# Attention with a routed mixture of experts: token rows that carry 32 expert weights, another routing order for the last block, and earlier loads of the first expert pairs

## The diff under test

- A row carries 32 weights (zero for the experts that the token didn't choose) instead of six, and grows from 276 to 302 values. The router makes them with one multiplication of scores and selection, and one by the reciprocal of their sum. The comparisons over 4 x 6 x 32 values (`hot`, `picked`) and their reduction go; their memory stays as scratch. The weights are ready in `router_slots`, no longer in the next `norm_out`.
- `pick_rows` loads four expert numbers into registers of VectorE and copies each tile's column of weights at the register's address; the destination is still taken by comparison, on half the width.
- GpSimd ties six scatters to each tile step from step 10 on (11 before), so that 48 instead of 54 are left for the loop with a pause after each scatter.
- The routing of block 7 comes ahead of products and additions of the shared expert, and `down` can be issued in halves.
- The first three pairs are loaded once the up products of block 3 are done (`s_up` at 16), the others still at 20.

```diff
-R_ID, R_W, R_TO, R_BASE, ROW = D, D + TOPK, D + 2 * TOPK, D + 3 * TOPK, D + 3 * TOPK + 2
+R_ID, R_W, R_TO, R_BASE, ROW = D, D + TOPK, D + TOPK + NE, D + 2 * TOPK + NE, D + 2 * TOPK + NE + 2
...
-        hot = sb("hot", [P, TB, TOPK, NE], F32)
-        picked = sb("picked", [P, TB, TOPK, NE], F32)
-        relu = [hot[:, :, :, :].rearrange("p t k e -> p (t k e)")[:, 0:256], x_n1[:, 0, :]]
-        xt_early = [picked[:, :, :, :].rearrange("p t k e -> p (t k e)")[:, 0:512],
-                    hot[:, :, :, :].rearrange("p t k e -> p (t k e)")[:, 256:768]]
+        scratch = [sb(f"scratch_{i}", [P, n], F32) for i, n in enumerate((768, 512))]
+        relu = [scratch[0][:, 0:256], x_n1[:, 0, :]]
...
-        pick = sb("pick", [P, 4, 2, TOPK], F32)
-        pair_w = sb("pair_w", [P, 8, 4, 2], F32)
+        pick = sb("pick", [P, 4, TOPK], F32)
+        picked_to = sb("picked_to", [P, 4], F32)
+        pair_w = sb("pair_w", [P, 8, 4], F32)
...
-            sp.wait_ge(s_up, 4 * 5)
+            sp.wait_ge(s_up, 4 * 4)
...
             for p in range(N_PAIRS):
+                if p == 2048 // (2 * ROW):
+                    sp.wait_ge(s_up, 4 * 5)
...
-            for T in range(11):
+            for T in range(10):
                 if T < 10:
                     normalise(T)
                 if T < 8:
                     for t in range(8 + 3 * T, 11 + 3 * T):
                         add_bias(t)
-            for T in range(11, NT + 2):
+            for T in range(10, NT + 2):
                 for k in range(TOPK):
                     slot_step(T, k)
-                    scatter((T - 11) * TOPK + k)
-            for i in range((NT + 2 - 11) * TOPK, NT * TOPK):
+                    scatter((T - 10) * TOPK + k)
+            for i in range((NT + 2 - 10) * TOPK, NT * TOPK):
                 scatter(i)
                 pause()
...
-                r, w = normed_blk(max(b - 1, 0)), weight[:]
-                dve.drain()
-                V.tensor_scalar(a, mv[:, :, 1], EPS, None, ALU.add)
-                V.tensor_scalar(half, mv[:, :, 1], EPS, -0.5, ALU.add, ALU.mult)
-                if b >= 1:
-                    V.tensor_reduce(w, picked[:], op=ALU.add, axis=AX_X)
...
+                dve.drain()
+                newton(mv[:, :, 1], y, a, half, tmp)
...
             def router_slots(b):
+                r = normed_blk(b)
+                w = r[:, :, R_W:R_W + NE]
+                dve.drain()
+                V.tensor_tensor(w, score[:], sel[:], ALU.mult)
+                V.tensor_scalar(r[:, :, R_TO:R_TO + TOPK], cst[:, C_DST:C_DST + TB * TOPK].rearrange("p (t k) -> p t k", t=TB),
+                                float(TB * b * P * TOPK), None, ALU.add)
+                dve.drain()
+                V.tensor_reduce(total[:], w, op=ALU.add, axis=AX_X)
                 dve.wait_ge(s_rk, b + 1)
                 V.tensor_tensor(key[:], ps[:, 5, 0:P].rearrange("p (t e) -> p t e", t=TB),
                                 base_e.unsqueeze(1).broadcast_to([P, TB, NE]), ALU.add).then_inc(s_rkr, 1)
@@ -881,13 +855,16 @@
                 if TB * b + 2 in SEG_END:
                     V.tensor_tensor(run_h[:], sel[:, 2, :], sel[:, 3, :], ALU.add)
                 dve.drain()
+                V.tensor_scalar(total[:], total[:], 1e-20, None, ALU.add)
                 V.tensor_tensor(key[:], key[:], sel[:], ALU.mult)
                 V.tensor_tensor(live, live, run_d[:], ALU.add)
...
+                V.reciprocal(total[:], total[:])
                 for i in range(TB):
                     V.max(best[:, i, :], key[:, i, :])
                 dve.drain()
-                V.tensor_copy(normed_blk(b)[:, :, R_ID:R_ID + TOPK], best[:, :, 0:TOPK])
+                V.tensor_scalar(total[:], total[:], tanh_g[:, 1:2], ROUTED_SCALE, ALU.mult, ALU.mult)
+                V.tensor_copy(r[:, :, R_ID:R_ID + TOPK], best[:, :, 0:TOPK])
                 V.tensor_scalar(slots[:, TB * b:TB * b + TB, :], best[:, :, 0:TOPK], -1.0, None, ALU.add)
...
-                V.tensor_tensor(hot[:], key[:].unsqueeze(2).broadcast_to([P, TB, TOPK, NE]),
-                                best[:, :, 0:TOPK].unsqueeze(3).broadcast_to([P, TB, TOPK, NE]), ALU.is_equal)
-                dve.drain()
-                V.tensor_tensor(picked[:], hot[:], score[:].unsqueeze(2).broadcast_to([P, TB, TOPK, NE]), ALU.mult)
-                dve.drain()
-
-            def router_weights(b):
-                r = normed_blk(b)
-                w = weight[:]
-                V.tensor_reduce(w, picked[:], op=ALU.add, axis=AX_X)
...
+                V.tensor_tensor(w, w, total[:].unsqueeze(2).broadcast_to([P, TB, NE]), ALU.mult).then_inc(s_slot, 1)
...
-            add_shared(0, 0)
-            add_shared(0, 1)
             router_groups(7)
             router_select(7)
+            add_shared(0, 0)
+            router_slots(7)
+            add_shared(0, 1)
             add_shared(1, 0)
-            router_slots(7)
-            router_weights(7)
-            add_shared(1, 1)
...
+            add_shared(1, 1)
...
             def pick_rows(q):
+                dve.load(regs[q % 2], exp_i[0:1, 4 * q:4 * q + 4])
                 for p in (2 * q, 2 * q + 1):
                     dve.wait_ge(s_ld[p % 6], 32 * (p // 6 + 1))
                     if q >= 8:
@@ -1009,12 +967,14 @@
                                 ALU.is_equal)
                 V.tensor_tensor(to_spill[:], r[:, :, R_BASE], spill[:, 4 * q:4 * q + 4], ALU.mult)
                 dve.drain()
-                V.tensor_tensor(pick[:], r[:, :, R_W:R_W + 2 * TOPK].rearrange("p a (c k) -> p a c k", c=2),
-                                is_e[:].unsqueeze(2).broadcast_to([P, 4, 2, TOPK]), ALU.mult)
-                dve.drain()
-                V.tensor_reduce(pair_w[:, q % 8, :, :], pick[:], op=ALU.add, axis=AX_X)
-                dve.drain()
-                V.tensor_tensor(place[:, q % 8, :], pair_w[:, q % 8, :, 1], to_spill[:], ALU.add).then_inc(s_pick, 1)
+                V.tensor_tensor(pick[:], r[:, :, R_TO:R_TO + TOPK], is_e[:], ALU.mult)
+                for j in range(4):
+                    e = dve.snap(regs[q % 2][j], min_val=0, max_val=NE - 1)
+                    V.tensor_copy(pair_w[:, q % 8, j:j + 1], r[:, j, R_W:R_W + NE][:, bass.ds(e, 1)])
+                dve.drain()
+                V.tensor_reduce(picked_to[:], pick[:], op=ALU.add, axis=AX_X)
+                dve.drain()
+                V.tensor_tensor(place[:, q % 8, :], picked_to[:], to_spill[:], ALU.add).then_inc(s_pick, 1)
...
+            def down(i, h, tiles=(0, 1)):
+                if 0 in tiles:
+                    if h == 0:
+                        pe.wait_ge(s_h, 4 * i + 4)
+                    if i == 0:
+                        pe.wait_ge((s_q, s_x1)[h], NT)
+                    else:
+                        pe.wait_ge(s_acc, 2 * i - 1 + h)
+                for t in [2 * h + a for a in tiles]:
                     for s in range(4):
                         ins = M(ps[:, 6 + h, t % 2 * D:(t % 2 + 1) * D], h_shared[i][:, s, t * P:(t + 1) * P], down_sh[:, s, :],
                                 start=s == 0, stop=s == 3, skip_group_check=True)
-                ins.then_inc(s_dn, 1)
+                if 1 in tiles:
+                    ins.then_inc(s_dn, 1)
...
             for s in range(4):
                 up(1, s)
-            down(0, 0)
             normed_2_t(7, 0)
             normed_2_t(7, 1)
-            down(0, 1)
+            down(0, 0, (0,))
             logits(7)
             up(2, 0)
             logits_t(7)
+            down(0, 0, (1,))
             up(2, 1)
             up(2, 2)
             up(2, 3)
+            down(0, 1, (0,))
+            ranks(7)
+            down(0, 1, (1,))
             down(1, 0)
-            ranks(7)
-            down(1, 1)
-            down(2, 0)
             pe.wait_ge(s_slot, NBLK)
...
-            down(2, 1)
+            down(1, 1)
...
             up(3, 2)
             up(3, 3)
-            for s in range(4):
-                up(4, s)
+            down(2, 0)
+            up(4, 0)
+            up(4, 1)
+            down(2, 1)
+            up(4, 2)
+            up(4, 3)
             pe.wait_ge(s_row, 1)
```

More of the change, by code:

```diff
@@ L145, in flamingo_block @@
         xt_late = att[:, 0:1024].rearrange("p (r n) -> p r n", r=2)
-        h_t = att[:, 1616:2128].rearrange("p (r n) -> p r n", r=2)
-        w_up = [att[:, i:i + 512].rearrange("p (j n) -> p j n", j=2) for i in (1104, 2128)]
+        h_t = att[:, 1720:2232].rearrange("p (r n) -> p r n", r=2)
+        w_up = [att[:, i:i + 512].rearrange("p (j n) -> p j n", j=2) for i in (1208, 2232)]
         x2t = [a.rearrange("p (c n) -> p c n", c=KC) for a in (
@@ L169, in flamingo_block @@
         masked_r = sb("masked_r", [P, TB, NE + 2], F32)
-        hot = sb("hot", [P, TB, TOPK, NE], F32)
-        picked = sb("picked", [P, TB, TOPK, NE], F32)
-        relu = [hot[:, :, :, :].rearrange("p t k e -> p (t k e)")[:, 0:256], x_n1[:, 0, :]]
```

(49 more changed lines are left out.)

## What the kernel has to compute

```python
# x: (4, 1024, 256), context: (4, 154, 192)
q, k, v = layernorm(x) @ W_q, context @ W_k, context @ W_v      # 8 heads of 64
x = x + tanh(g_xattn) * (softmax(q k^T / 8 + mask) v @ W_o + b_o)

h = layernorm(x)
scores = sigmoid(h @ gate_w.T)                                  # 32 experts in 8 groups
sc = scores + e_bias
groups = the 4 groups whose two best sc have the largest sum
idx = top 6 of sc inside those groups
w = scores[idx] / (scores[idx].sum() + 1e-20) * 2.5
routed = sum over the 6 experts: relu(h @ up_w[e].T)**2 * w @ down_w[e].T
shared = relu(h @ shared_up_w.T)**2 @ shared_down_w.T           # inner size 512
x = x + tanh(g_ffn) * (routed + shared)
```

## The kernel as it stood

| what | before |
|---|---|
| median of the runs | 843.96 us |
| the profiled execution: its time, its span | 846.0 us, 844.2 us |
| TensorE matmuls busy | 727.9 us, 86% of the span |
| VectorE busy | 519.0 us, 61% |
| ScalarE busy | 451.5 us, 53% |
| GpSimd busy | 491.3 us, 58% |
| 210 to 260 us (attention), of 50: TensorE, VectorE | 46.02, 37.19 |
| 560 to 620 us (pairs), of 60: TensorE, VectorE, share of the DMA engines | 53.45, 30.16, 0.66 |
| 680 to 740 us (pairs with parts), of 60: the same | 51.95, 43.52, 0.88 |
| mean granted TensorE clock | 0.964 of full |

### Profiler output for the unedited kernel

The page is one execution under the profiler, slowest core; times in us unless marked ns, Lnnn a source line. Parts: engine busy times, 40 slices in busy tenths (PEclk is TensorE's granted clock), DMA queues, the critical chain, the costliest instruction groups (busy, mean ns, idle before and its releaser), DMA issues.

```text
span 844.2 us, 17709 instructions
## 1 busy us (share of the span) xinstructions
PE 727.9 (86%) x5360; PEld 613.4 (73%) x5360; DVE 519.0 (61%) x1782; ACT 451.5 (53%) x1299; POOL 491.3 (58%) x532
## 2 busy tenths in 40 slices
PE   6979889989989899779987997988889987898867
PEld 5868777877778788555737886877787776877655
DVE  0766668677686768644722545534477677777673
ACT  1267557696868777615243544445545464446520
POOL 1245333565655555667886566556566666666672
PEclk9989999999999999998997999999999999999997
DMA  9940000252222223427386555555788798988754
GB/s 317 369 138 2 2 1 21 83 188 85 86 86 84 82 88 119 154 91 276 114 289 208 156 176 157 158 151 165 233 288 274 240 300 273 292 267 297 217 191 138
DMA packets 78238, 144.72 MB, mean 171 GB/s; under 512 B 13751, under 2 KB 60098, under 8 KB 77121
## 3 DMA queue, kind: packets, MB, share of 16 engines
q1 hardware_dynamic: 51472, 67.46, 25.9%
q0 software_dynamic: 19968, 52.34, 16.8%
q10 hardware_dynamic: 6704, 23.80, 9.1%
HBM read 78.00 MB, written 69.73 MB: 175 GB/s over the span
## 4 chain that ended last, share of the span: by engine, by line
PE 48%; DVE 12%; ACT 11%; issue 8%; another core or an unknown queue 6%; POOL 6%; DVEq 5%; DMA 2%; ACTq 1%; SPq 0%
PE ps L1408 8%; PE ps L1393 8%; PE ps L1195 6%; PE ps L1381 5%; POOL routed_rows L443 4%; PE ps L1092 4%; PE ps L1289 3%; ACT att L530 3%; PE ps L1146 3%; PE ps L1182 3%; PE ps L1205 3%; ACT big L530 2%; POOL bias_o L437 2%; DMA picked<-in_mask 2%
## 5 line engine op out<-in xcount | busy, mean ns | idle before, releaser
L1408 PE MATMUL ps<-big,att 128*128 x448 | 124.5, 402 | 49.7 <-issue 10.5
L443 POOL DMA_INDIRECT routed_rows<-x_n,slots x120 | 119.3, 994 | 79.3 <-issue 22.2
L480 POOL DMA_INDIRECT token_parts<-hid,place x112 | 117.6, 1050 | 72.5 <-PE ps L1381 36.6
L621 ACT ACTIVATE att<-ps 128x512 f32<-128x512 f32 x106 | 63.2, 597 | 165.1 <-PE ps L1381 76.7
L1408 PEld LDWEIGHTS ps<-big,att 128*128 128x128 f32 x448 | 80.3, 195 | 75.0 <-issue 67.6
L1393 PEld LDWEIGHTS ps<-att 128*128 128x128 f32 x848 | 116.1, 199 | 5.9
L1393 PE MATMUL ps<-att 128*128 128x128 f32 x848 | 116.7, 283 | 0.0
L1195 PE MATMUL ps<-att,big 128*64 128x128 f32 x1024 | 73.8, 282 | 20.9 <-issue 8.5
L530 ACT ACTIVATE att<-ps,nmax,rstd 128x154 f32<-128x154 f32 x176 | 82.0, 492 | 15.2 <-issue 8.7
L1195 PEld LDWEIGHTS ps<-att,big 128*64 128x64 f32 x1024 | 60.7, 139 | 31.3 <-issue 13.2
L634 ACT ACTIVATE att<-big 128x256 f32 x224 | 80.6, 412 | 1.1 <-issue 0.7
(11 more groups left out here) (254 smaller groups left out, 1461.1 us busy)
## 6 DMA issues: line engine op xcount, KB each, us to landing
mid<-routed_rows SPq DMA_DIRECT2D x224, 138.0 KB
big<-token_parts ACTq DMA_DIRECT2D x19, 768.0 KB
x_n<-token_parts ACTq DMA_DIRECT2D x9, 768.0 KB
routed_rows<-pad_row SPq DMA_DIRECT2D x1, 4416.0 KB
routed_rows<-pad_row SPq DMA_DIRECT2D x32, 138.0 KB
x_all<-in_x SPq DMA_DIRECT2D x4, 1024.0 KB, 12.8
big<-in_x_t SPq DMA_DIRECT2D x4, 1024.0 KB, 14.8
big<-in_w_moe SPq DMA_DIRECT2D x2, 2048.0 KB
```

Source lines behind the costliest of these rows:

```text
L443: nc.gpsimd.indirect_dma_start(rows, bass.IndirectOffsetOnAxis(ap=slots[:, t, k:k + 1], axis=0), normed(t), None).then_inc(s_sca[t // TB % ...
L480: nc.gpsimd.indirect_dma_start(parts, bass.IndirectOffsetOnAxis(ap=place[:, p // 2 % 8, p % 2 * 2 + j:p % 2 * 2 + j + 1], axis=0), y_sb[p ...
L621: A.activation(xt(p), ps[:, p % 2, :], ACT.Copy).then_inc(s_xts, 1)
L1408: ins = M(ps[:, 6 + p % 2, j * D:(j + 1) * D], h_t[:, p % 2, j * P:(j + 1) * P], w_exp[:, bass.ds(e, 1), 256:512].rearrange("p a n -> p (a ...
```

## Expected

TensorE was taken to bound the kernel nearly everywhere, busy for nine tenths of the attention and of the plain pairs. Terms: 844.0 - 6 - 1 - 2 + 4 = 839.0 us, 8 times in 10 between 828 and 850 us.

## Timing with the edit

The edit hardly moved the run time (+0.42%).

The kernel after takes 845.61 us (median of 42 runs, 839.38 to 851.5), the kernel before 841.74 us in 42 runs beside it. The ratio is 1.0042, with a 95% interval from 1.0027 to 1.0057: slower by 0.4%, where 839 us and probably faster was forecast. On the chip of the second set of experiments it was 1.0090 (1.0058 to 1.0122).

The account below looks back on a forecast made before the run.

Parts of the forecast that it names:

- -6 and -1 us at the start of the pairs: Start of the pairs: loading three pairs from block 3's products removes TensorE's waits, 6.0 us, and slow products after idling, 1 us.
- -2 us for the router: Router in attention: VectorE saves some 2 us in each of eight blocks; 2 us of the 16 us counted.
- +4 us for the copies: Pairs, VectorE: register load and four copies add 1 us per two pairs; 0.15 us stays about 28 times, 4 us.
- 0 for the wider rows: Pairs: rows 9% longer load DMA engines that are 88% busy; counted as 0 us.
- The way to slower that I called strongest: Pairs with parts: VectorE becomes the limit, 1 us less 0.4 us of slack paid 28 times, 17 us; time 852 us.
- The shorter tail of scatters is off the path: Start of the pairs: the shorter scatter tail gains nothing itself, since the early pairs need only the first two blocks.

## Review

### Why the prediction was wrong

Forecast was a fall from 844.0 to 839 us, as -6 and -1 us at the start of the pairs, -2 us for the router, +4 us for the copies and 0 for the wider rows. Measured was a rise of 0.4%, 845.61 us beside 841.74 us. That 845.61 lies in the forecast range of 828 to 850 us says little: the direction was wrong, and no term but that of the copies came near what was measured.

The main cause: the change has a gain of about 1%, and two costs that together are larger. A row of 1208 bytes makes the padding writes slow and the pairs late: with rows of 1216 bytes and nothing else altered the kernel after went from 847.80 to 840.63 us, from 1.009 to 0.998 of the kernel before on that chip. The copies at register addresses cost another 0.7 to 0.8%: put alone into the kernel before they made it 1.0079, and with the comparison in their place the kernel with 1216-byte rows went from 0.998 to 0.991. With both undone the rest of the change is faster, at 0.991 (0.988 to 0.994).

- **The row loads wait for the up products of block 4; loaded at block 3's, 6 us of waiting and 1 us behind it go.** This step failed twice. The loads weren't held by the up products alone: SyncE issued 32 padding writes for 21.15 us just ahead of them (419.26 to 440.41 us), and the loads came at 441.08 us. The profile had that, in SyncE's own timeline, and I read only TensorE's wait. The earlier routing of block 7 moved the padding forward, and the loads with it, by 7.8 us to 433.24 us. But TensorE could start on the rows 11.0 us after issue instead of 3.8, and the transposes started 0.6 us earlier (444.28 against 444.87 us), with 6.29 us of waiting where 6.0 us were to go. The 1 us behind it didn't go either: TensorE's granted clock was 0.50 of full (1.2 of 2.4 GHz) from 442 to 451 us, at the end of the idle stretch and behind it, as it was from 444 to 450 us in the kernel before. The idea was right where the writes kept up: with 1216-byte rows TensorE found the first rows there (440.01 us, no wait for a transfer). The Trainium skill, page "DMA: Bandwidth & Descriptors", section "Queues, rings and completion order", states that on each DMA engine the descriptors of a queue are consumed in ring order. The trace agrees: with the padding's packets counted by their start, the last of the 4,096 (32 writes of 128 rows) started 6.7 us or more behind the issue of the last write in the kernel after, and 1.5 us or more behind it in the kernel before and with 1216-byte rows; the loads are on the same queue. With the three loads moved ahead of 20 of the writes the kernel took 850.13 us, no less than the 847.80 us of the kernel after on that chip: the wait had only moved to the fourth pair (8.52 us).
- **"Rows that are 9% longer load DMA engines that are 88% busy; I count 0."** This term was put at nothing, and the wider rows cost about 1%, elsewhere than I looked. In the second half of the pairs, which I looked at, row loads took 60.2 ns a packet with 1104 bytes and 62.9 with 1208 (from 620 to 800 us, before and after). The writes changed much more: padding packets went from 50.7 to 77.1 ns, and while they were written the DMA engines went from a share of 0.86 to full. It isn't the bytes, since 1216-byte packets took 53.4 ns. 1104 and 1216 are multiples of 16 and 1208 only of 8; that this is the line wasn't tried at other sizes. The Trainium skill, page "DMA: Bandwidth & Descriptors", section "How a descriptor splits into AXI transactions", says that a descriptor which starts off a 256-byte boundary fetches extra bytes. By that section's rule, an estimate for rows that lie one behind another, rows of 1104, 1208 and 1216 bytes would need 38.5, 42 and 41 beats of 32 bytes, so that 1208 would cost 2% more than 1216. The measurement decides, and it sets the 1208-byte writes about 45% above.
- **The register load and four small copies add 1 us every two pairs, and 0.15 us of it stays in the second half: 4 us.** The mechanism holds. The addition was 0.70 us (2.09 against 1.39 us), and some 6 us of the kernel went, 0.8%. Over 56 double steps 0.7 us is 39 us, so that about a sixth stays. My mistake was to charge only the half with additions of parts: the traces with the copies took 3.25 to 3.31 us a pair in the first half too, those without them, on the same chips, 3.15 to 3.22 (the kernel before, at its lower clock, 3.24). The way to slower that I called strongest, 17 us because VectorE becomes the limit in the second half, didn't come.
- **VectorE saves 2 us in each of eight blocks, and 2 us of the 16 show.** None showed: the products behind attention start at 382.44 us against 382.11 us. TensorE didn't gain from the shorter router in attention.
- **The shorter tail of scatters is off the path.** No run takes it alone. But the step that ties scatters to tiles from 10 on isn't free by itself: with the old router and the new order the kernel was 4.6% slower, since the weights weren't ready and GpSimd stood 8.74 us and then scattered in bursts. It goes with the shorter router only.

What stays open: with 1216-byte rows the first transposes come 6.4 us earlier than in the kernel after, but in the two traces only 2 us of that are left at the ninth pair (466.6 against 468.6 us), while the timed medians differ by 7.2 us. The traces show where part of it comes back: with 1216-byte rows TensorE's granted clock was full from 441 to 454 us, TensorE stood 3.57 us for ScalarE until 455.13 us, and the clock was 0.50 of full from 455 to 460 us. The kernel after had its stretch at 0.50 earlier, from 443 to 452 us, and none there. What held ScalarE and TensorE at that point isn't shown, and one trace each, of executions that differ by several microseconds, doesn't say more. Nor do the costs add up exactly on different chips: the kernel after was at 1.004 in the first comparison and at 1.009 on the second chip.

### What to carry to other kernels

When a wait is to be removed by starting a transfer earlier, look at the issuing queue's own timeline: what it issues ahead, for how long, and what is still in flight behind it. When a row in DRAM changes its size, compare the time of one packet at the old and the new size, for writes and for reads, the slowest packets as well as the mean, and try a size a few bytes larger. On an engine whose busy share is only about 60%, 0.7 us more between two operations that another engine waits for still cost about a sixth of itself here.

### What the runs showed of the hardware

- Writes to DRAM rows of 1208 bytes took 77 to 80 ns a packet on average in the padding, those of 1216 bytes 53 ns and of 1104 bytes 51 to 58 ns, with the same code and at about the same rate of issue (21.2 to 21.7 us for 32 writes). The medians were 53 to 60, 53 and 49 ns; 14 to 17% of the 1208-byte packets took over 100 ns, and 0.1% of the 1216-byte ones. Scatters at the same time took 281 to 293 ns a packet of four rows with 1208 bytes, 221 ns with 1216 and 199 to 217 ns with 1104.
- SyncE needed about 0.66 us for each padding write at a register address, a register load for every four of them included (21.15 us for 32), whatever the row's size.
- Four VectorE copies of 128x1 values at register addresses took 0.56 us together, and the register load ahead of them delayed the next operation by 0.2 us.
- TensorE's granted clock was at its lower level, 0.50 of full, at the end of an idle stretch of 5 to 8 us at the start of the pairs and behind it (444 to 450 us in the kernel before, 442 to 451 us and 443 to 452 us in two traces of the kernel after).
